# Attention and ternary feed-forward layer: a shorter passage into the loop, the last relative-value block turned on chip, outputs from two queues

**Trace summary.** How to read it: one execution, slowest core, us unless ns; L and a number is a source line. 1 busy time by engine, 2 the same in 40 slices (tenths; PEclk the granted TensorE clock), 3 DMA queues, 4 the chain that set the end, 5 groups by cost and what they waited for, 6 DMA issues and landing times.

```text
span 453.2 us, 24589 instructions
## 1 busy us (share of the span) xinstructions
PE 400.2 (88%) x10258; PEld 334.6 (74%) x10258; DVE 397.4 (88%) x759; ACT 399.5 (88%) x776; POOL 331.4 (73%) x400
## 2 busy tenths in 40 slices
PE   0889788778999999999999999999999999999743
PEld 0355455477888888888888888888888888888533
DVE  8879756638989899999999999999999999999754
ACT  2889999639999999999999999999999999999600
POOL 6466787525776778887988888888988888887700
PEclk9999999969999999999999999999999999999996
DMA  7625654783121524242634524242533424245995
GB/s 163 204 67 147 113 103 117 165 128 101 37 52 41 97 50 88 61 75 63 102 62 85 97 49 85 61 76 62 103 70 72 97 50 86 57 80 96 167 200 170
DMA packets 159526, 43.06 MB, mean 95 GB/s; under 512 B 122320, under 2 KB 156600, under 8 KB 159288
## 3 DMA queue, kind: packets, MB, share of 16 engines
q1 hardware_dynamic: 152304, 40.19, 43.0%
q10 hardware_dynamic: 7112, 1.31, 1.9%
HBM read 21.55 MB, written 16.79 MB: 85 GB/s over the span
## 4 chain that ended last, share of the span: by engine, by line
DVE 36%; PE 29%; issue 12%; ACT 2%; POOL 1%; DVEq 0%; ACTq 0%; POOLq 0%
DVE mcol L1301 17%; DVE mx L1256 9%; PE ps_s L1145 9%; PE ps_o L1063 6%; DVE own L1268 5%; PE ps_t L1133 5%; PE ps_r L1087 3%; DVE big L1260 3%; PE ps_s L1041 2%; PE ps_s L1046 2%; ACT big L1217 1%; PE ps_s L1123 1%; PE ps_r L252 1%; DVE xr L1291 1%; ACT s L1175 1%
## 5 line engine op out<-in xcount | busy, mean ns | idle before, releaser
L887 POOL TENSOR_TENSOR big<-p,big 128x512 f16<-128x512 f32 x128 | 148.6, 1161 | 56.8 <-ACT big L1217 53.3
L1046 PE MATMUL ps_s<-by_q_room,e 96*128 96x64 f16 x2048 | 103.2, 192 | 0.0
L1041 PE MATMUL ps_s<-qbd,kst 96*128 96x128 f16 x1024 | 99.5, 219 | 3.1 <-PEq L300 2.5
L1301 DVE TENSOR_REDUCE mcol<-ps_t 128x4 bf16<-128x512 bf16 x128 | 88.0, 687 | 16.0 <-PE ps_t L1133 12.9
L1256 DVE TENSOR_TENSOR mx<-s,ps_s 128x512 bf16<-128x512 bf16 x128 | 86.9, 679 | 3.2 <-ACT s L1175 2.1
L1260 DVE TENSOR_TENSOR big<-ps_y,big 128x512 f16<-128x512 f32 x128 | 87.3, 682 | 0.5 <-ACT big L1217 0.4
L1145 PE MATMUL ps_s<-negid,mcol 128*128 128x128 bf16 x1024 | 79.4, 220 | 7.7 <-DVE mcol L1301 2.1
L1046 PEld LDWEIGHTS ps_s<-by_q_room,e 96*128 96x128 f16 x2048 | 85.4, 97 | 0.0
L1175 ACT ACTIVATE s<-ps_s 128x512 bf16<-128x512 f32 x128 | 77.6, 606 | 7.2 <-PE ps_s L1046 6.7
L276 POOL COPY by_q_room<-qrel 96x256 uint32<-96x256 uint32 x128 | 78.2, 626 | 5.6 <-POOLq L300 3.1
L1197 ACT ACTIVATE ps_y<-ps_s 128x512 f32<-128x512 f32 x128 | 75.7, 591 | 6.4 <-PE ps_s L1145 4.5
(11 more groups left out here) (111 smaller groups left out, 532.0 us busy)
## 6 DMA issues: line engine op xcount, KB each, us to landing
rel_dram<-xr SPq DMA_DIRECT2D x32, 256.0 KB, 3.0
xr<-rel_dram SPq DMA_DIRECT2D x60, 128.0 KB, 3.7
kst<-big SPq DMA_DIRECT2D x48, 64.0 KB, 2.0
qrel<-qr_dram SPq DMA_DIRECT2D x192, 16.0 KB
qbd<-q_dram SPq DMA_DIRECT2D x192, 16.0 KB
y_dram<-big SPq DMA_DIRECT2D x4, 512.0 KB, 2.9
big<-y_dram SPq DMA_DIRECT2D x4, 512.0 KB, 5.7
out<-big SPq DMA_DIRECT2D x8, 256.0 KB, 3.2
```

The lines of the kernel that those rows point to most:

```text
L887: nc.gpsimd.tensor_tensor(probs[:, k // 8, 1, 1, k % 8, :], p32[:, k % 2, 1, :], probs[:, k // 8, 0, 1, k % 8, :], ALU.subtract).then_inc( ...
L1041: nc.tensor.matmul(bank[:, P * g:P * g + P], kst[:, g, S * k + P * kh:S * k + P * kh + P], rhs, start=(g == 0), stop=False, skip_group_che ...
L1046: ins = nc.tensor.matmul(bank.rearrange("p (h q j) -> p h q j", q=Q0, j=J)[:, :, q, :], e4[:, first:first + P], rhs.rearrange("p (h j) -> ...
L1301: nc.vector.tensor_reduce(mcol[:, k % 2, :], ps_tb, X_AXIS, ALU.max).then_inc(mcol_ready, 1)
```

**Starting point.**

| what | value |
|---|---|
| time before, median of 3 runs | 455.97 us (455.13 to 457.04) |
| the profiled execution, its time | 454.97 us |
| the profiled execution, its span | 453.2 us |
| PE, DVE, ACT, POOL busy | 400.2, 397.4, 399.5, 331.4 us |
| DMA | 43.06 MB, mean 95 GB/s |
| PE, DVE, ACT busy from 90 to 100 us (windows) | 8.35, 2.58, 2.15 us of 10 |
| granted PE clock, 85 to 90, 90 to 95, 95 to 100, 100 to 105 us | 1.00, 0.68, 0.64, 1.00 |
| granted PE clock, 435 to 440, 440 to 445, 445 to 450 us | 1.00, 0.50, 0.50 |
| DMA rate, 430 to 435, 435 to 440, 440 to 445, 445 to 450 us | 272, 121, 279, 82 GB/s |
| the chain that ended last, by engine | DVE 36%, PE 29%, issue 12% |

**Reference program.**

```python
xn = layernorm(x)                                  # x: 16 x 256 x 128, float32
q, k, v = (heads(xn @ W.T + b) for W, b in ...)    # 16 heads of 8
idx = clip(r[None, :] - r[:, None], -128, 128) + 128
scores = (q k^T + einsum('bhqd,qkd->bhqk', q, rel_k[idx])) / sqrt(8)
w = softmax(scores)
att = w v + einsum('bhqk,qkd->bhqd', w, rel_v[idx])
h = relu(xn @ ternary(W1).T + b1)
out = x + (att @ Wo.T + bo) + (h @ ternary(W2).T + b2)
```

**Change tried.** In the first block ScalarE normalizes the first chunk before it reorders Wv, and VectorE begins with the statistics of the first rows; what it did before them (the ones in `gv`, the bfloat16 identities, `hmask`) is spread over chunks 1 to 4. The last chunk's `key_low` and `values` move behind the end of the first block. The last chunk's second feed-forward product on PE, which stood whole behind the scores of unit 1, is done in two halves, before the transposes of units 0 and 2; VectorE adds it in unit 2 and no longer in unit 1.

At the end, the second half of the last relative-value block goes to its own PSUM bank (`ps_y`). The last block is no longer stored to DRAM and loaded back: VectorE transposes it out of PSUM in squares of 32, takes the reciprocals of the denominators and spreads them, and PE multiplies both by the identity back into PSUM, where the high and low part are added. The block before it is finished by GpSimd in whole, and one denominator step of the block before that is moved into the loop's last units. The first output part is added before these steps, the two last parts are projected in exchanged order, and each part's two halves are stored by SP and by ScalarE's queue.

```diff
+            act.wait_ge(x_in[0], 16)
+            normalize(0)
             act.wait_ge(w_in, 48)
             nc.scalar.activation(wv_by_d.rearrange("p (g d h) -> p g d h", g=G, d=HD),
                                  wqkv[:, 2, :].rearrange("p (g h d) -> p g d h", g=G, d=HD), ACT.Copy).then_inc(wv_ready, 1)
-            act.wait_ge(x_in[0], 16)
-            normalize(0)
             copy_xT(0)
...
-            nc.vector.memset(gv[:, :, HD:2 * HD], 1.0)
-            dve.wait_ge(ident_ready, 1)
-            nc.vector.tensor_copy(identb[:, :], identf[:, :])
-            nc.vector.tensor_scalar(negid[:, :], identf[:, :], -1.0, None, ALU.mult)
-            nc.vector.tensor_reduce(hmask[:, :], identf[:, :].rearrange("p (q h) -> p h q", h=HH), X_AXIS, ALU.add)
 
             dve.wait_ge(x_in[0], 16)
             variance(0, sums(0))
...
                     hidden_low(c, f)
-                key_low(c)
                 if c < NCH - 1:
+                    dve.wait_ge(khi_ready, c + 1)
+                    key_low(nc, v, c).then_inc(klo_ready, 1)
                     low_input(c + 1)
-                values(c)
+                    values(c)
+                if 0 < c < 4:
+                    nc.vector.memset(gv[:, third(c - 1), HD:2 * HD], 1.0)
+                if c == 4:
+                    dve.wait_ge(ident_ready, 1)
+                    nc.vector.tensor_copy(identb[:, :], identf[:, :])
+                    nc.vector.tensor_scalar(negid[:, :], identf[:, :], -1.0, None, ALU.mult)
+                    nc.vector.tensor_reduce(hmask[:, :], identf[:, :].rearrange("p (q h) -> p h q", h=HH), X_AXIS, ALU.add)
                 if c == 0:
 
...
-    banks = ((ps_s[:, 0, 0, :], ps_s[:, 0, 1, :]), (ps_s[:, 1, 0, :], ps_s[:, 1, 1, :]), (ps_t[:, :], ps_o[:, :]), (ps_s[:, 0, 0, :], ps_s[:, 0, 1, :]))
+    banks = ((ps_s[:, 0, 0, :], ps_s[:, 0, 1, :]), (ps_s[:, 1, 0, :], ps_s[:, 1, 1, :]), (ps_s[:, 0, 0, :], ps_s[:, 0, 1, :]), (ps_t[:, :], ps_o[:, :]))
+    OUT_ORDER = (0, 1, 3, 2)
+    identf = v["identf"]
+    inv = s0[:, 0:4 * H].bitcast(F32)
...
 
+        def save_out(eng, m, half):
+
+            bg, qh = OUT_PARTS[m]
+            b0 = 8 * bg + 4 * half
+            eng.wait_ge(y_sum_ready, 2 * OUT_ORDER.index(m) + half + 1)
+            eng.dma_start(out_t[qh, :, b0:b0 + 4, :], y_v[:, qh, b0:b0 + 4, :]).then_inc(y_sum_out, 16)
...
             low_part(NQB - 1, UNITS - 1)
-            add_high(BG * NQB - 3)
-            add_low(BG * NQB - 3)
-            normalize(BG * NQB - 3)
+            for m in (BG * NQB - 3, BG * NQB - 2):
+                add_high(m)
+                add_low(m)
+                normalize(m)
...
             load_relative(last - 1)
+            load_rest(3)
             load_rest(2)
-            load_rest(3)
-            for half in range(2):
-                save_relative(last, half)
-            sp.wait_ge(att_ready, last - 1)
-            for half in range(2):
-                load_last(sp, half, range(0, 2))
-            for m in range(len(OUT_PARTS)):
-                for half in range(2):
-                    save_out(m, half)
+            for m in OUT_ORDER:
+                save_out(sp, m, 0)
             sp.wait_ge(y_sum_out, 16 * 2 * len(OUT_PARTS))
...
-                if first % QH == 0:
+                ends = (qb, bg, first) >= (NQB - 1, BG - 1, QH)
+                bank = ps_y if ends else ps_r
+                if first % QH == 0 and not ends:
 
                     wait(pe, rel_moved, 2 * (BG * qb + bg) + first // QH)
...
+            def turn_back(half):
+
+                bank = (ps_r, ps_y)[half]
+                pe.wait_ge(turned, half + 1)
+                for low in range(2):
+                    nc.tensor.matmul(bank[:, 0:P], rT[:, half, 2 * P * low:2 * P * low + P], identf[:, :],
+                                     start=(low == 0), stop=False, skip_group_check=True)
+                pe.wait_ge(spread_ready, half + 1)
+                nc.tensor.matmul(bank[:, P:2 * P], rT[:, half, P:2 * P], identf[:, :], start=False, stop=True,
+                                 skip_group_check=True).then_inc(back_ready, 1)
+
             def project(m):
 
                 bg, qh = OUT_PARTS[m]
                 if m == 0:
                     pe.wait_ge(wo_in, 16 * H)
                     pe.wait_ge(exp_ready, ALL - 1)
-                pe.wait_ge(att_ready, (BG * NQB // KH, BG * NQB - 2)[qh])
+                pe.wait_ge(att_ready, (BG * NQB // KH, BG * NQB - 1 - bg)[qh])
                 if m == 1:
                     pe.wait_ge(exp_ready, ALL)
-                if m == 2:
+                if m == 3:
                     pe.wait_ge(mcol_ready, ALL)
                     pe.wait_ge(own_ready, ALL // 2)
-                wait(pe, last_ready, (0, 2 + 2 * bg)[qh])
+                    pe.wait_ge(last_ready, 2)
                 for half in range(2):
-                    wait(pe, y_sum_ready, 2 * (m - 3) + half + 1 if m == 3 else 0)
+                    wait(pe, y_sum_ready, half + 1 if m == 2 else 0)
...
             def body(qb, last):
                 for k in range(UNITS):
                     n = UNITS * qb + k
+                    if n == 0:
+                        pe.wait_ge(last_key_low, 1)
+                        down_part(nc, v, ps_r[:, :], (0, 1), None)
+                    if n == 2:
+                        down_part(nc, v, ps_r[:, :], (2, 3), None)
+                        add_bias(nc, v, ps_r[:, :], 0).then_inc(rest_ready, 1)
                     pe.wait_ge(max_ready, n + 1)
                     wait(pe, mcol_ready, n)
                     for g in range(G):
...
                         scores(qb + 1, 0)
-                    if qb == 0 and k == 0:
-                        down_part(nc, v, ps_r[:, :], range(FT), None)
-                        add_bias(nc, v, ps_r[:, :], 0).then_inc(rest_ready, 1)
...
             pv(NQB - 1, UNITS - 1)
             for part in range(4, 8):
                 relative(NQB - 1, 1, part)
-            project(1)
-            project(2)
-            project(3)
+            for half in range(2):
+                turn_back(half)
+            for m in OUT_ORDER[1:]:
+                project(m)
...
@@ -1211,6 +1227,8 @@
                     if qb == 0 and k == 8:
 
                         act.wait_ge(q_out[1], 32)
+                    if qb == 0 and k == 14:
+
                         act.wait_ge(v["kst_last"], 16 * PARTS * G)
...
-            move_relative(NQB - 1, 1, 0)
-            move_relative(NQB - 1, 1, 1)
-            act.wait_ge(att_ready, BG * NQB - 2)
-            for half in range(2):
-                load_last(act, half, range(2, 4))
+            for m in OUT_ORDER:
+                save_out(act, m, 1)
...
                     nc.vector.tensor_reduce(mcol[:, k % 2, :], ps_tb, X_AXIS, ALU.max).then_inc(mcol_ready, 1)
-                    if qb == 0 and k == 1:
+                    if qb == 0 and k == 2:
 
                         dve.wait_ge(rest_ready, 1)
...
+                    if n == ALL - 2:
+                        denominators(BG * NQB - 3, 0)
+                    if n == ALL - 1:
+                        denominators(BG * NQB - 3, 1)
...
+            key_low(nc, v, NCH - 1).then_inc(last_key_low, 1)
+            v4, v_hi, v_lo = value_parts(v, NCH - 1)
+            nc.vector.tensor_copy(v_hi, v4).then_inc(last_value_high, 1)
+            dve.wait_ge(last_value_high, 1)
+            nc.vector.tensor_tensor(v_lo, v4, v_hi, ALU.subtract)
             maximum(0, 0)
             loop(dve, body)
...
+            def turn(half):
+
+                dve.wait_ge(rel_ready, 2 * (BG * NQB - 1) + half + 1)
+                dve.wait_ge(rel_out[half], 16 * (BG * NQB - 1))
+                nc.vector.transpose(rT[:, half, :].rearrange("p (y g d h) -> p g h y d", y=4, g=G, d=HD),
+                                    (ps_r, ps_y)[half][:, :].rearrange("p (n h) -> p h n", h=H)).then_inc(turned, 1)
+                dve.wait_ge(turned, half + 1)
+                den = rT[:, half, P:2 * P].rearrange("p (g d h) -> p g d h", g=G, d=HD)
+                own = inv[:, H * half:H * half + H].rearrange("p (g o h) -> p g o h", g=G, o=1)
+                nc.vector.reciprocal(own[:, :, 0, :], den[:, :, 0, :]).then_inc(inv_ready, 1)
+                dve.wait_ge(inv_ready, half + 1)
+                nc.vector.tensor_copy(den, own.to_broadcast([P, G, HD, HH])).then_inc(spread_ready, 1)
+
+            def finish(half):
+
+                bank = (ps_r, ps_y)[half]
+                sums = block_of_att(BG * NQB - 1)[:, 4 * half:4 * half + 4]
+                added, spread = (bank[:, P * i:P * i + P].rearrange("p (x s b) -> p x b s", x=4, s=4) for i in range(2))
+                dve.wait_ge(back_ready, half + 1)
+                dve.wait_ge(out_summed, ALL // 2)
+                nc.vector.tensor_tensor(sums, sums, added, ALU.add).then_inc(last_added, 1)
+                dve.wait_ge(last_added, half + 1)
```

(54 more changed lines are left out.)

**Forecast.** The prediction took engine waits at start, passage and end as what changes, around a loop about 90% busy that hardly does: 455.97 - 2.0 - 5.0 - 8.3 = 440.7 us, between 436.5 and 446.0.

**Outcome.** Run time went down by 3.2%.

The changed kernel took 441.62 us, the median of its runs, against 455.76 us before; the ratio is 0.9679, with a 95% interval of 0.9644 to 0.9713, which is 14.6 us of 455.8. A run of 478.75 us, at a mean granted clock of 0.76, is left out of the ratio but not of the median. The profiled execution took 441.06 us, its span is 439.3 us against 453.2.

What follows compares the result with a forecast made beforehand.

Steps and rivals of the forecast that it cites:

- the start: First block's opening: VectorE begins some 2.5 us earlier, but GpSimd's memset lasts until 6.67 us, so ScalarE gains about 2 us.
- the end: After the loop: the last block skips DRAM; gain 9.3 us less 1.0 for stores pressing on DMA, net 8.3.
- the loop: Between passage and end, PE, DVE and ACT each about 90% busy: hardly changes, so each gain carries to the end.
- VectorE's turn: At the end: turning the last block on chip costs VectorE perhaps 1.3 us a half, estimated as two 128x512 passes.
- The forecast of the last addition: At the end: by VectorE's order of work the last addition starts near 440.5 us instead of 449.76, gain 9.3.
- the stores press on one another: At the end: eight 256 KB stores, six within 5 us, press on DMA and end the kernel about 1 us later.
- the passage: First block into loop: PE enters some 1.5 us earlier, half the feed-forward matmuls fill a wait; gain 5.3 less 0.3, 5.0.
- about 0.65 of full clock: At the passage: the clock at which the old 3.60 us of feed-forward matmuls between scores and shift were said to run.
- the second half's cost: At the passage: the feed-forward product's second half costs at most 1 us, partly hidden; 0.3 us deducted.
- a loop in a slower rhythm: Rival: 128 units of 2.5 us each take 0.13 us more, costing 16.6 us, giving 457.3; any slower outcome had chance 0.02.

Runs made afterwards that it cites:

- 40 extra matmuls: Kernel with the last block's DRAM round trip put back, plus 40 unread 128x128 matmuls on PE before the last projection; 449.36 us, ratio 0.9863 to the kernel before.

**Why the prediction was right in its sum and off in its parts.**

The prediction was 440.7 us; 441.6 us were measured. The main cause of the gain is that the last relative-value block no longer goes through DRAM: with the store and the load put back alone, the kernel took 0.9875 of the time before instead of 0.9679, which is 8.9 us (5.9 to 11.9) of 14.6, and in the traces 8.2 us of 13.9. The sum came out closer than its parts: in the traces the start gave 1.0 us less than forecast, the end 1.4 more, and the loop took 1.7 back. That these nearly cancel is luck.

**The end, forecast 8.3 us, 9.7 in the traces.** The forecast said that the last block's way out of PSUM and back (9.3 us, with VectorE idle 4.8 us) and a last projection at half clock would go, and that VectorE's turn would cost 1.3 us a half. The mechanism was right: with the round trip put back, the chain of waits held the store for 6.17 us and the load for 3.21, and the last projection took 3.75 us instead of 1.95. The turn took 1.64 us a half (1.08 for the transpose, 0.25 and 0.23 for reciprocals and copy, and the gaps between them). The forecast of the last addition went by VectorE's order of work. In the chain of the changed kernel PE sets it instead, with projections back to back from 429.19 to 434.56 us, and it came 11.0 us sooner (15.2 less the 4.2 us gained in earlier stages) rather than the 9.3 forecast. From the last addition's end to the end of the span it is then 4.0 us instead of 2.75, so 1.3 us were given back, forecast 1.0; that the stores press on one another there, as forecast, was not tested by itself. With the whole end of before and only start and passage changed, the ratio was 0.9915, 10.8 us above that of the changed kernel; that trace has 9.3 us of it behind the last maximum and 1.9 at the passage.

**The passage, forecast 5.0 us, 4.9 in the traces.** Forecast were an earlier entry and a feed-forward product that fills a wait instead of standing between scores and shift. With the product whole in its old place the loop's fourth unit (unit 3) came 3.2 us later, counted from the end of the first block; with the last values split before the block's end it came 3.1 us later. These two add to more than 4.9 us. Both contain a cause that the forecast had only as a property of the old kernel, the clock of TensorE: 1.1 us of the first (32 matmuls in 3.21 us instead of 2.12) and 1.8 of the second. Before, PE was idle 2.46 us at the border and then, after 1.1 us of scores at full clock, idle 1.29 us more; in this second gap the clock fell. From 92 to 98 us it was 0.50, so the 32 matmuls took 3.60 us. The forecast put them at about 0.65 of full clock, which is the mean over 5 us and not their own. In the changed kernel PE was idle 1.17 and 0.60 us, the clock stayed at 1.00, and 32 matmuls took 2.12 us. The Trainium skill, TensorE: Matmul & The Clock Gate, section "What's actually happening", says that the half rate is the default and that activity releases it. The traces agree in part: the clock was 0.50 while PE was idle from 440 to 445 us in the old kernel and 1.00 in its busy loop, but it is shown as 1.00 in the first 10 us of the old kernel too, where PE did nothing. The forecast put the second half's cost at 0.3 us; the gain at the second unit (6.45 us with the start) exceeds that at the fourth (5.90) by 0.55 us, in which VectorE's addition, moved to the third unit, is contained.

The gain of the passage is also not the same in every execution. SyncE's issuing of transfers is now the last to leave the first block. Of four profiles with the same code up to there, two had its last issue end near 88.1 to 88.4 us instead of 87.15: PE was idle 2.3 to 2.8 us, the clock fell, to a mean of 0.66 to 0.69 from 90 to 95 us, and the fourth unit came 1.9 to 2.5 us later.

**The start, forecast 2.0 us, 1.0 in the traces: the step that failed.** The forecast followed the wait for GpSimd and found 2 us. It overlooked that ScalarE's first activation brings the load of its table with it. Before, the load ran at 4.02 us, ahead of an activation that waited for weights; with the order changed it ran at 8.38 us behind the shift, 1.28 us on the path. With the table loaded early the first normalization started 1.26 us sooner and the loop's fourth unit came 1.45 us sooner, and the end of the first block came 2.2 us sooner than before the change, which is about what was forecast; the whole time fell by 0.8 us, less than its uncertainty. The Trainium skill, ScalarE: Activation LUTs, section "What ACT_TABLE_LOAD costs", gives about 1,283 ns for the load, the same for every set; the trace has 1.28 us. The same section of the Trainium skill adds a drain of about 1,380 ns to every switch of sets; behind this first load the activation follows within 0.01 us (8.38 + 1.28 to 9.67 us), so the trace has the load alone.

**The loop, forecast unchanged.** From unit 3 to unit 127 it took 317.1 us before and 318.8 after. In the six experiments it took 315.7 to 318.3 us with the same loop. Almost all of the 1.7 us arises between units 27 and 51, where units 31 to 47 took 42.7 us; with the same code there two other profiles had 40.8 and 40.6 us for them. So executions of one loop differ by more than the 1.7 us, and no cause in the change is shown for them.

The strongest way in which the forecast could have failed, a loop in a slower rhythm at 457.3 us, did not come: per unit the loop took 2.557 us before and 2.571 after.

**What to carry to other kernels.**

Price a wait at a border between stages by what it does to the next stage's clock as well: here a wait of 2.46 us instead of 1.17 at the border cost 1.3 us itself and 1.8 us in matmuls at half rate, and with independent matmuls put into the next wait the clock stayed at 1.00, where without them it fell; behind a border wait of 2.3 us or more it fell in spite of them. When the order of one engine's first instructions changes, look where its table load goes: ahead of the wait it cost nothing here. And a last block that goes through DRAM only to change its layout is worth turning on chip where nothing is left to hide the transfer behind: here that was 8.2 us of a tail of 29.1.

**What the runs showed of the hardware.**

- The granted clock fell after, within and between short gaps of PE, and the gap alone does not tell when. With the last values split before the border PE was idle from 86.58 to 89.04 us, and the clock fell within that gap, near 88.4. In the kernel before the gap was as long (2.46 us), yet the clock was 1.00 until the next one, of 1.29 us, and fell there, near 91.8. With the end of before put back, a gap of 2.29 us ended at 88.88, and the clock fell near 90.0 while PE was at work. With 40 extra matmuls PE had worked 9.1 us without a break at 1.00, was idle 2.32 us, and was at 0.50 within 0.5 us of working again. The changed kernel's gaps at the border, 1.17 and 0.60 us, were not followed by a fall.
- VectorE turned 128x512 float32 out of PSUM in 32x32 squares, with strided input and output, in 1.08 us; a plain 128x512 addition takes 0.68 us.
- Issue of 12 transfers of 64 KB (the stacked keys) held SyncE's queue 8.43 us, 0.7 us each, and this queue, not a computing engine, set the end of the first block once VectorE's work was moved off it: in the changed kernel and in five experiments its last issue ended between 85.70 and 88.76 us, and the next block always started 0.40 to 0.41 us behind it.
